# Fewer scatters beside the last attention unit, and another pace of sums, roots and page copies in an expert layer

## The chip, the core and the metric

The kernel runs on one core of a Trainium2 chip. A core has TensorE (matrix products), VectorE, ScalarE, GpSimd and SyncE, each with its own queue of instructions, and 16 DMA engines. The metric is the device time of one execution in microseconds (us), median of three runs.

## The reference

Input x is 4 batches of 1024 tokens with 128 features. First comes causal attention with 16 heads of 8 features, with a layer norm over each head's queries and keys, a residual and a layer norm. Then comes a mixture of experts:

```python
logits = x @ router_w.T + expert_bias                     # 160 experts
probs = sigmoid(logits)
top_w, top_idx = top_k(probs, 8)
top_w = 2.5 * top_w / (sum(top_w) + 1e-9)
routed = sum over the 8 chosen e of top_w[e] * silu(x @ w_gate[e].T) @ w_down[e].T
shared = silu(x @ w_gate_shared.T) @ w_down_shared.T
out = layernorm(x + routed + shared)
```

`w_gate` is 64 x 128 per expert and `w_down` 128 x 64. The whole is in float32 to the reference's precision.

## The kernel before, in words

The program is three blocks, one after the other: `project` (queries, keys, values), `attend`, and `finish` (the expert layer). At a block's end each engine drains its work, and none starts the next block until all have done so.

`attend` has 16 units, (batch b, group g of four heads), each of 40 tiles numbered k. Beside the tiles of batch b runs the routing of batch b-1: its attention output is projected, normed and scored, the eight experts of a token are picked, and each token's row gets a place in a list that is sorted by expert. GpSimd then scatters the rows to those places in DRAM with indirect DMAs (`route.scatter`, line 597, 128 rows each, 64 for a batch). `scatter_at` says which scatter goes to which tile k of a unit; there are up to 22 slots a unit, `K_SCATTER`. Eight of them lie in tiles 0 to 17, and 14 in tiles 24 to 37. Scatters that find no slot in `attend` are done at the start of `finish`, three of them ahead of the root of chunk 6, three ahead of that of chunk 7, and the others behind (a chunk is 512 tokens, a tile of tokens 128; 8 chunks, 32 tiles). At a unit's end with g >= 2 GpSimd adds a bias to the residual of the next chunk (line 579).

`finish` first routes batch 3 and turns the experts' weights so that they lie in SBUF as `w_all`. Then comes its loop over `NS` = 152 steps, 38 a batch: two "own" steps (the shared expert on 512 tokens each) and 36 steps of 8 pages. A page is 64 rows of one expert. Step n of a page kind:

- SyncE loads `xg` (512 rows of the sorted list, 256 KB) three steps ahead and stores `y` (the results, 256 KB) two steps behind;
- VectorE (`stage`, line 1808) copies the weights of 7 pages to `w_st`, each from the place in `w_all` that a register names, and ScalarE (`stage`, line 1743) copies those of the eighth;
- TensorE turns `xg` (line 2007), multiplies step n-1 by the gate weights (line 1977), which waits for both engines' copies, and step n-2 by the down weights (line 1997);
- ScalarE copies the turned rows (line 1779), applies silu (line 1784) and copies the result to `y` (line 1790).

When all results of a batch are stored, GpSimd gathers them back, in the tokens' order (`gather(t)`, line 1687): tile t of 128 tokens takes 8 indirect DMAs into `rows`, a ring of three slots, so that gather t waits for the sums of tile t-3. VectorE sums tile t (`add_up`, lines 1834 to 1851) in five pieces: four with two scaled additions each, and one with the last addition and the statistics. `pieces_at` spreads the pieces of the first 24 tiles over the steps; they stand in VectorE's queue behind that step's copies. The pieces of one batch's tiles go beside the steps of the next batch, and the last 8 tiles are summed after the loop. When a chunk's four tiles are summed, GpSimd computes the roots (`take_root2`, lines 1692 and 1694), VectorE scales the chunk (`scale`, line 1860) and SyncE stores it (`store_out`). `own`, the buffer in which a chunk is summed, has four slots; `load_own(c)` fills one with the residual and shared expert, and waits for the store of chunk c-4. `own_at` and `out_at` say at which steps SyncE does this:

```python
for t in range(TILES):
    ...
    gather(t)
    if t % CT == 0 and t:
        take_root2(t // CT - 1)
```

Of the kernel before, what the change touches and what calls it, by code (L numbers as in the profile page):

```python
# [888 lines left out]
def attend(nc, sem, passed, loads, qk_stored, cst, v_all, q6, k6, o_ring, route, weights):  # L889
# [4 lines left out]
    with ctx:  # L894
# [137 lines left out]
        rows_at = {c: k for k, c in K_ROWS.items()}  # L1032
        for b in range(1, BATCH):
            for g in range(GROUPS):
                for k in K_SCATTER:
                    chunks = CPB if g == 3 else sum(k > rows_at[c] + 1 for c in range(CPB)) if g == 2 else 0
                    if n < CT * TOPK * (CPB * (b - 1) + chunks):
                        scatter_at[b, g, k] = n
                        n += 1
# [453 lines left out]
def finish(nc, sem, passed, cst, sgT, sdT, o_ring, m, route, weights, out):  # L1493
# [3 lines left out]
    with ctx:  # L1497
# [58 lines left out]
        owns = [sum(step[0] == "own" for step in steps[:n]) for n in range(NS + 1)]  # L1556
        XG, Y, WST = len(xg), len(y), len(w_st)
        AHEAD = XG - 1
        ACT_PAGES = 1
        DVE_PAGES = PAGES - ACT_PAGES  # L1560

        xg_loaded = [sem(f"xg_loaded{n}") for n in range(XG)]
        xg_turned = sem("xg_turned")
# [19 lines left out]


        PIECES = 5
        pieces_at = [[] for _ in range(NS + 10)]
        for at in range((TILES - KT) * PIECES):
            b, i = at // (KT * PIECES), at % (KT * PIECES)
            pieces_at[B_STEPS * (b + 1) + 9 + i * B_STEPS // (KT * PIECES)].append((at // PIECES, at % PIECES))
        own_at = {}  # L1590
        for n, pieces in enumerate(pieces_at):
            for t_, piece in pieces:
                if t_ % CT == 0 and piece == 0:
                    own_at[n - 4] = t_ // CT
        out_at = {n + 12: c for n, c in own_at.items() if c}

        def made(eng, n):
            if steps[n][0] == "own":
# [6 lines left out]
        @block.sync  # L1605
        def _(sp):
            def load(n):
                step = steps[n]
                if n >= XG:
                    sp.wait_ge(xg_turned, n - XG + 1)  # L1610
                    if steps[n - XG][0] == "own":
                        made(sp, n - XG)
                if step[0] == "own":
                    if step[1] in C:
                        sp.wait_ge(m.x1_stored[step[1]], 16)
                    sp.dma_start(xg[n % XG][:, :, :].rearrange("p a e -> p (a e)"), m.x1[step[1]]).then_inc(xg_loaded[n % XG], 16)
                else:
                    if step[2] == 0:
                        for k in range(CPB):
                            sp.wait_ge(m.scattered[CPB * step[1] + k], SCATTERED)  # L1620
                    sp.dma_start(xg[n % XG][:, :, :], m.xs[step[1]][FIRST + step[2] * CH:FIRST + (step[2] + 1) * CH, :].rearrange("(p a) e -> p a e", p=P)
                                 ).then_inc(xg_loaded[n % XG], 16)

            def store(n):
                step = steps[n]
                made(sp, n)
                if step[0] == "own":
                    sp.dma_start(m.own[step[1]], y[n % Y][:, :, :].rearrange("p a e -> p (a e)")).then_inc(y_stored[n % Y], 16)
                else:
                    sp.dma_start(m.ys[step[1]][FIRST + step[2] * CH:FIRST + (step[2] + 1) * CH, :].rearrange("(p a) e -> p a e", p=P), y[n % Y][:, :, :]  # L1630
                                 ).then_inc(y_stored[n % Y], 16)

            def load_own(c):
                if c < 2 * CPB:
                    sp.wait_ge(m.scattered[c + 2 * CPB], SCATTERED)
                    sp.wait_ge(m.x1_stored[c + 2 * CPB], 16)
                n = steps.index(("own", c))
                sp.wait_ge(y_stored[n % Y], 16 * (n // Y + 1))
                if c >= 2 * CPB:
                    sp.wait_ge(out_stored[c % (2 * CPB)], 16 * (c // (2 * CPB)))  # L1640
                sp.dma_start(own[c % (2 * CPB)].rearrange("p a e -> p (a e)"), m.own[c]).then_inc(own_loaded[c % (2 * CPB)], 16)

            def store_out(c):
                sp.wait_ge(fin_ready, c + 1)
                sp.dma_start(out[c * CH:(c + 1) * CH, :].rearrange("(a p) e -> p a e", p=P), own[c % (2 * CPB)]
                             ).then_inc(out_stored[c % (2 * CPB)], 16)

            for n in range(weights.BUFS, weights.BUFS + 2):
                weights.load(sp, n)
            for c in C:  # L1650
                route.store_x1(sp, c)
            for n in range(weights.BUFS + 2, W_LOADS):
                weights.load(sp, n)
            route.store_te(sp, BATCH - 1)
            sp.wait_ge(route_done, 1)
            sp.wait_ge(m.te_moved, 16 * BATCH)
            for b in range(BATCH):
                sp.dma_start(te_row[b], m.te[b].rearrange("(o p) a -> o (p a)", o=1)[:, 0:PAGES_B]).then_inc(te_loaded, 16)

            sp.wait_ge(w_turned, W_STEPS + 1)  # L1660
            for n in range(AHEAD):
                load(n)
            for n in range(NS):
                if n + AHEAD < NS:
                    load(n + AHEAD)
                if n >= 2:
                    store(n - 2)
                if n in own_at:
                    load_own(own_at[n])
                if n in out_at:  # L1670
                    store_out(out_at[n] - 1)
            for n in range(NS - 2, NS):
                store(n)
            for c in C:
                load_own(c)
            for c in range(C[0] - 1, CHUNKS):
                store_out(c)
            for n in range(2 * CPB):
                sp.wait_ge(out_stored[n], 16 * (CHUNKS // (2 * CPB)))

        @block.gpsimd
        def _(pool):
# [22 lines left out]
            for t in range(TILES):  # L1705
                if t % KT == 0:
                    last = B_STEPS * (t // KT + 1)
                    for n in range(Y):
                        pool.wait_ge(y_stored[n], 16 * len(range(n, last, Y)))
                gather(t)  # L1710
                if t % CT == 0 and t:
                    take_root2(t // CT - 1)
            take_root2(CHUNKS - 1)
            for c in range(CHUNKS):
# [1 line left out]

        @block.scalar
        def _(act):
            expert_of = act.alloc_register("late_expert")

            def keep_w(n):
                turned, of = ps_w[n % 2], slice(n * W_EXP, (n + 1) * W_EXP)
# [10 lines left out]
            def stage(n):  # L1733
                if n >= NS or steps[n][0] == "own":
                    return
                b, i = steps[n][1:]
                if i == 0:
                    act.wait_ge(te_loaded, 16 * BATCH)
                act.reg_load(expert_of, te_row[b][0:1, PAGES * i + DVE_PAGES:PAGES * (i + 1)])
                if n >= WST:  # L1740
                    act.wait_ge(downed, n - WST + 1)
                e = act.snap(expert_of, min_val=0, max_val=EXPERTS)
                act.copy(w_st[n % WST][:, PAGES - 1, :], w_upper[:, bass.ds(e, 1), :].rearrange("p o w -> p (o w)")
                         ).then_inc(staged_too, 1)

            act.copy(w_all[:, EXPERTS, 0:INTER], sgT[:, :])
            keep_w_to(0, 2)
# [46 lines left out]
        def _(dve):  # L1794
# [3 lines left out]
            def stage(n):  # L1798
                b, i = steps[n][1:]
                if i == 0:  # L1800
                    dve.wait_ge(te_loaded, 16 * BATCH)
                dve.reg_load(experts_of, te_row[b][0:1, PAGES * i:PAGES * (i + 1)])  # L1802
                if n >= WST:
                    dve.wait_ge(downed, n - WST + 1)
                for q in range(DVE_PAGES):
                    e = dve.snap(experts_of[q], min_val=0, max_val=EXPERTS)  # L1806
                    of = w_upper if q % CT // 2 else w_all
                    done = nc.vector.tensor_scalar(w_st[n % WST][:, q, :], of[:, bass.ds(e, 1), :].rearrange("p o w -> p (o w)"),  # L1808
                                                   1.0, None, ALU.mult)
                done.then_inc(staged, 1)  # L1810
# [78 lines left out]
            for n in range(NS + 2):  # L1889
                if n < NS and steps[n][0] != "own":  # L1890
                    stage(n)
                if n >= 2 and steps[n - 2][0] == "own":
                    add_own(n - 2)
                for t, piece in pieces_at[n]:
                    if t % CT == 1 and piece == 0 and t > CT:
                        scale(t // CT - 1)
                    add_up(t, piece)
            for n in range(NS + 2, len(pieces_at)):
                for t, piece in pieces_at[n]:
                    if t % CT == 1 and piece == 0 and t > CT:  # L1900
                        scale(t // CT - 1)
                    add_up(t, piece)
            for t in range(TILES - KT, TILES):
                for piece in range(PIECES):
                    add_up(t, piece)
                if t % CT == 1:
                    scale(t // CT - 1)
            scale(CHUNKS - 1)
            for r in experts_of:
                dve.free_register(r)  # L1910
# [145 lines left out]
```

## Time and profile before

| | |
|---|---|
| median of three runs | 1261.31 us (1260.69 to 1267.53) |
| the profiled execution's own time | 1260.1 us |
| its span, first to last instruction | 1258.4 us |
| busy: TensorE, VectorE, ScalarE, GpSimd | 945.1, 855.4, 696.6, 653.3 us |
| mean granted TensorE clock | 0.877 |

Times in the profile count from the span's start. PE is TensorE, DVE VectorE, ACT ScalarE, POOL GpSimd, SP SyncE; a q behind the name is the engine's queue. "Idle before" is an engine's idle time ahead of an instruction, with what ended it in brackets; "issue" is idle time in which nothing that the profile shows was waited for. `attend` runs from 99 to 722 us, the steps of `finish` from 787 to 1158, and its last eight tiles from 1165 on.

### The profile page before, as it was taken

The page shows a single profiled execution, that of the slowest core. Times are in us where ns is not written, and L with a number is a line of the kernel's source. Part 1 is how long each engine was busy: PE and PEld are TensorE (multiplying, and loading weights), DVE is VectorE, ACT ScalarE, POOL GpSimd, SP SyncE. Part 2 cuts the span into 40 slices and gives each one's busy share as a digit, 9 for nine tenths or more (in the row PEclk, how much of TensorE's full clock was granted, in tenths as well). Part 3 has the DMA queues.
Part 4 walks back from the last instruction along what each step waited for, and adds up shares of the span by engine and source line. Part 5 has one row for each costly group of instructions (what it writes and reads, how often), then busy time and mean ns, then how long its engine had stood idle before and what let it go on. Part 6 is the DMA issues. An engine that isn't in the chain of part 4 may idle for free. (4 is left out here: it accounts for less than half of the span.)

```text
span 1258.4 us, 30847 instructions
## 1 busy us (share of the span) xinstructions
PE 945.1 (75%) x10577; PEld 529.4 (42%) x10577; DVE 855.4 (68%) x2641; ACT 696.6 (55%) x1486; POOL 653.3 (52%) x735
## 2 busy tenths in 40 slices
PE   6726999998999889999896487899888687786000
PEld 3302444443443443344431165667666565564000
DVE  1767888778898788877881054675786786876323
ACT  3630466666556556565655367787766575675000
POOL 5100121221158761777527567761776766767775
PEclk9975699999989899898997789999988898999555
DMA  4672233333314343432334078897877797886211
GB/s 137 218 226 100 85 107 106 115 131 114 106 49 162 141 143 106 135 131 101 135 112 137 32 199 213 276 297 267 282 263 250 233 294 214 276 277 209 72 50 54
DMA packets 152821, 206.23 MB, mean 164 GB/s; under 512 B 44791, under 2 KB 76253, under 8 KB 152669
## 3 DMA queue, kind: packets, MB, share of 16 engines
q1 hardware_dynamic: 134876, 166.50, 40.6%
q0 software_dynamic: 17792, 37.78, 9.9%
q8 instruction: 85, 1.39, 0.5%
q14 instruction: 68, 0.55, 0.2%
HBM read 89.64 MB, written 114.30 MB: 162 GB/s over the span
## 5 line engine op out<-in xcount | busy, mean ns | idle before, releaser
L1223 DVE TENSOR_REDUCE top<-ps_top 128x1 f32<-128x512 f32 (+1 forms) x512 | 305.7, 650 | 69.2 <-PE ps_top L1360 51.1
L1170 ACT ACTIVATE prob<-ps_s 128x512 f32<-128x512 f32 (+1 forms) x512 | 260.9, 577 | 133.3 <-PE ps_s L1377 84.8
L1687 POOL DMA_INDIRECT rows<-expert_out,idx x256 | 261.8, 1023 | 114.6 <-issue 74.8
L597 POOL DMA_INDIRECT expert_in<-x_ring,idx x256 | 249.9, 976 | 82.1 <-issue 68.0
L1360 PE MATMUL ps_top<-k,q 56*128 56x512 bf16 (+3 forms) x768 | 230.3, 358 | 45.3 <-DVEq L1330 31.2
L1808 DVE TENSOR_SCALAR late<-w_all 128x192 f32 x1008 | 206.2, 273 | 73.9 <-issue 51.4
L1377 PE MATMUL ps_s<-q,k 56*128 56x512 bf16 (+3 forms) x768 | 203.8, 346 | 10.1 <-ACT prob L1170 4.2
L1393 PE MATMUL ps_o<-prob,v_now 128*32 128x512 f32 (+3 forms) x1536 | 176.9, 534 | 21.9 <-POOL prob L1128 16.8
L1128 POOL TENSOR_SCALAR_AFFINE_SELECT prob<-prob 128x512 f32<-128x512 f32 x128 | 81.5, 648 | 186.2 <-ACT prob L1170 127.6
L1977 PE MATMUL bank<-late 128*64 128x64 f32 x2304 | 105.8, 238 | 48.6 <-DVE late L1808 40.6
L2007 PE MATMUL bank<-cst,xg 128*128 128x128 f32 x608 | 106.5, 300 | 25.5 <-DMA xg<-expert_in 21.9
L1377 PEld LDWEIGHTS ps_s<-q,k 56*128 56x128 bf16 x768 | 56.3, 95 | 161.6 <-ACT prob L1170 65.4
L1977 PEld LDWEIGHTS bank<-late 128*64 128x64 f32 x2304 | 86.7, 147 | 77.0 <-issue 59.9
L1363 PE MATMUL ps_top<-causal,pick 64*128 64x128 bf16 x512 | 105.9, 231 | 0.0
L1360 PEld LDWEIGHTS ps_top<-k,q 56*128 56x128 bf16 x768 | 65.8, 96 | 94.1 <-DVE top L1223 51.4
L1997 PE MATMUL ps_d<-late 64*64 64x128 f32 x2304 | 104.7, 297 | 0.0
L1790 ACT COPY y<-ps_d 128x512 f32<-128x512 f32 x144 | 84.4, 586 | 34.9 <-PE ps_d L1997 33.2
L1779 ACT COPY late<-bank 128x512 f32<-128x512 f32 x152 | 88.9, 585 | 21.5 <-PE bank L2007 21.1
L1834 DVE SCALAR_TENSOR_TENSOR x_ring<-rows,w_top,x_ring 128x128 f32<-128x128 f32 x128 | 44.1, 344 | 82.3 <-DMA rows<-expert_out,idx 82.2
L1364 PE MATMUL ps_top<-causal,pick 64*128 64x64 bf16 x512 | 94.1, 198 | 0.0
L2007 PEld LDWEIGHTS bank<-cst,xg 128*128 128x128 f32 x608 | 68.0, 148 | 56.0 <-DMA xg<-expert_in 30.0
L1784 ACT ACTIVATE late<-bank 128x256 f32<-128x256 f32 x152 | 58.9, 387 | 50.0 <-PE bank L1977 46.2
(221 smaller groups left out, 1233.6 us busy)
## 6 DMA issues: line engine op xcount, KB each, us to landing
expert_in<-zeros SPq DMA_DIRECT2D x16, 2304.0 KB, 10.9
xg<-expert_in SPq DMA_DIRECT2D x144, 256.0 KB
expert_out<-y SPq DMA_DIRECT2D x144, 256.0 KB
q<-q_split SPq DMA_DIRECT2D x32, 224.0 KB
k<-k_split SPq DMA_DIRECT2D x32, 224.0 KB
expert_in<-x_ring,idx POOLq DMA_INDIRECT x256, 2.2
rows<-expert_out,idx POOLq DMA_INDIRECT x256
q_split<-part SPq DMA_DIRECT2D x8, 384.0 KB, 2.6
```

The costliest lines, as they stand in the source:

```text
L597: pool.indirect_dma_start(m.xs[c // CPB], bass.IndirectOffsetOnAxis(ap=m.idx[:, t, k:k + 1], axis=0), m.x1_ring[:, c % (2 * CPB), t % CT, ...
L1170: act.activation(prob[:, slot + heads[0], 0:n], bank[:, 0:n], ACT.Exp).then_inc(prob_ready, 1)
L1223: nc.vector.reduce_max(top[:, heads[0], cols[0]:cols[0] + 1], scored, AX.X).then_inc(top_taken, 1)
L1360: done = nc.tensor.matmul(bank[:, end - w:end], q6[g][half, h // 2, i * P:(i + 1) * P], k6[g][half, h // 2, j0:j0 + w], start=True, stop=n ...
L1363: nc.tensor.matmul(bank[:, end - P:end], pick[rows, 0, :], causal[rows, :], start=False, stop=False)
L1377: done = nc.tensor.matmul(bank[:, at * n:(at + 1) * n], k6[g][half, h // 2, j * P:(j + 1) * P], q6[g][half, h // 2, (c + 1) * CH - n:(c + ...
L1393: done = nc.tensor.matmul(ps_o[VPAD * h:VPAD * (h + 1), CH - n:CH], v_now[g % 2][:, j, VW * h:VW * h + VPAD], prob[:, (GH * m + h) % PROBS ...
L1687: pool.indirect_dma_start(rows[t % 3][:, k, :], None, m.ys[t // KT], bass.IndirectOffsetOnAxis(ap=m.idx[:, t, k:k + 1], axis=0)).then_inc( ...
L1808: done = nc.vector.tensor_scalar(w_st[n % WST][:, q, :], of[:, bass.ds(e, 1), :].rearrange("p o w -> p (o w)"), 1.0, None, ALU.mult)
L1977: done = nc.tensor.matmul(ps_h[n % 2][a // 2 * INTER:(a // 2 + 1) * INTER, cols], w_st[n % WST][:, CT * h + a, GATE_AT[a // 2]:GATE_AT[a / ...
L1997: done = nc.tensor.matmul(ps_d[n % 2][h * PAGE:(h + 1) * PAGE, a // 2, cols], hT[n % 2][rows_, tokens], w_st[n % WST][rows_, CT * h + a, D ...
L2007: done = nc.tensor.transpose(ps_xT[n % 2][:, a * P:(a + 1) * P], xg[n % XG][:, a, :], cst[:, C_ID:C_ID + P])
```

## The change

1. In the last unit (b = 3, g = 3) only the first eight slots of `K_SCATTER` are used. The other 14 scatters go to the start of `finish`, behind the two roots.
2. `take_root2(c)` follows the gather of tile 4c+6 (before: 4c+4), and `scale(c)` precedes the sums of tile 4c+7 (before: 4c+5); after the loop it likewise stands ahead of a tile.
3. The 120 pieces of sums in the loop start at step 50 (before: 47) and go on at 41 steps for each 40 pieces, without a new start at each batch (before: 38 steps for each 40). What is left at the loop's end follows there.
4. `store_out(c-1)` comes 24 steps behind `load_own(c)` (before: 12). At the end chunk 3 is stored ahead of the loads of chunks 6 and 7, and 4 to 7 behind.
5. From step 38 on, in every even step, ScalarE copies the weights of two pages and VectorE of six.

```diff
-                for k in K_SCATTER:
+                for k in K_SCATTER[:8] if (b, g) == (BATCH - 1, GROUPS - 1) else K_SCATTER:
...
-        ACT_PAGES = 1
-        DVE_PAGES = PAGES - ACT_PAGES
+        dve_pages = [PAGES - 1 if n < B_STEPS or n % 2 else PAGES - 2 for n in range(NS)]
...
-        pieces_at = [[] for _ in range(NS + 10)]
+        pieces_at = [[] for _ in range(NS + 30)]
         for at in range((TILES - KT) * PIECES):
-            b, i = at // (KT * PIECES), at % (KT * PIECES)
-            pieces_at[B_STEPS * (b + 1) + 9 + i * B_STEPS // (KT * PIECES)].append((at // PIECES, at % PIECES))
+            pieces_at[B_STEPS + 12 + at * (B_STEPS + 3) // (KT * PIECES)].append((at // PIECES, at % PIECES))
...
-        out_at = {n + 12: c for n, c in own_at.items() if c}
+        out_at = {n + 24: c for n, c in own_at.items() if c}
...
-            for c in C:
-                load_own(c)
-            for c in range(C[0] - 1, CHUNKS):
+            in_loop = sum(n < NS for n in out_at)
+            for c in range(in_loop, C[0] - 2):
+                store_out(c)
+            load_own(C[0])
+            load_own(C[1])
+            for c in range(C[0] - 2, CHUNKS):
                 store_out(c)
...
-                if t % CT == 0 and t:
+                if t % CT == 2 and t > CT:
                     take_root2(t // CT - 1)
...
-            expert_of = act.alloc_register("late_expert")
+            experts_of = [act.alloc_register(f"late_expert{q}") for q in range(2)]
...
-                act.reg_load(expert_of, te_row[b][0:1, PAGES * i + DVE_PAGES:PAGES * (i + 1)])
+                first = dve_pages[n]
+                act.reg_load(experts_of[:PAGES - first], te_row[b][0:1, PAGES * i + first:PAGES * (i + 1)])
                 if n >= WST:
                     act.wait_ge(downed, n - WST + 1)
-                e = act.snap(expert_of, min_val=0, max_val=EXPERTS)
-                act.copy(w_st[n % WST][:, PAGES - 1, :], w_upper[:, bass.ds(e, 1), :].rearrange("p o w -> p (o w)")
-                         ).then_inc(staged_too, 1)
+                for q in range(first, PAGES):
+                    e = act.snap(experts_of[q - first], min_val=0, max_val=EXPERTS)
+                    done = act.copy(w_st[n % WST][:, q, :], w_upper[:, bass.ds(e, 1), :].rearrange("p o w -> p (o w)"))
+                done.then_inc(staged_too, 1)
...
-                for q in range(DVE_PAGES):
+                for q in range(dve_pages[n]):
...
-                    if t % CT == 1 and piece == 0 and t > CT:
+                    if t % CT == 3 and piece == 0 and t > CT:
                         scale(t // CT - 1)
                     add_up(t, piece)
...
             for t in range(TILES - KT, TILES):
+                if t % CT == 3:
+                    scale(t // CT - 1)
                 for piece in range(PIECES):
                     add_up(t, piece)
-                if t % CT == 1:
-                    scale(t // CT - 1)
```

## Rows read from the trace of the kernel before

**Rows 1.** busy us by stage: PE, PEld, DVE, ACT, POOL; clock, DMA share, GB/s

```profile
787.00:864.00 77.00, 70.10 (x1277) 52.54 (x1276) 52.42 (x247) 61.34 (x144) 45.23 (x47) 0.96 0.86 287
864.00:958.00 94.00, 78.36 (x1329) 59.32 (x1330) 70.12 (x328) 63.60 (x149) 64.40 (x61) 0.89 0.80 260
958.00:1058.00 100.00, 76.57 (x1330) 57.94 (x1330) 74.54 (x347) 64.03 (x149) 70.73 (x68) 0.91 0.79 254
1058.00:1158.00 100.00, 75.07 (x1328) 56.62 (x1327) 76.07 (x351) 64.64 (x150) 68.30 (x70) 0.95 0.79 253
```

**Rows 2.** who waited for whom, 862 to 1158: us in total, times, longest

```profile
PE bank L1977 <- DVE late L1808: 39.6, 28, 5.3
...
POOL rows L1687 <- DMA expert_out<-y: 37.0, 3, 27.9
...
DVE x_ring L1834 <- DMA rows<-expert_out,idx: 21.1, 9, 3.9
...
POOL o_ring L1692 <- DVEq L1854: 15.1, 5, 5.6
...
PE bank L1977 <- ACT late L1743: 0.5, 1, 0.5
```

**Rows 3.** GpSimd in order of time: start, us, what, idle before it

```profile
874.35 1.00 POOL L1687 DMA_INDIRECT rows<-expert_out,idx  x1 [27.93 <-DMA expert_out<-y]
...
1130.05 0.24 POOL L1692 TENSOR_SCALAR o_ring<-o_ring 128x4 f32<-128x4 f32 x1 [5.63 <-DVEq L1854]
...
1165.16 0.94 POOL L1687 DMA_INDIRECT rows<-expert_out,idx  x1 [1.82 <-DMA expert_out<-y]
...
1246.88 0.94 POOL L1687 DMA_INDIRECT rows<-expert_out,idx  x1 [0.30 <-issue]
...
1253.10 1.04 POOL L1694 TENSOR_TENSOR o_ring<-o_ring,power 128x4 f32<-128x4 f32 x1
```

**Rows 4.** end of the attention block: median ns in the middle, start us

```profile
L894 POOLq DRAIN  x1: 21425/21425/21425, 700.2 to 700.2; - x1
...
L894 DVEq DRAIN  x1: 328/328/328, 706.2 to 706.2; - x1
```

**Rows 5.** around that block's end, in order of time

```profile
694.70 0.97 POOL L597 DMA_INDIRECT expert_in<-x_ring,idx  x1 [0.15 <-issue]
...
711.12 0.96 POOL L597 DMA_INDIRECT expert_in<-x_ring,idx  x1 [0.30 <-issue]
712.10 1.27 POOL L579 TENSOR_TENSOR late<-late,bo_row 128x512 f32<-128x512 f32 x1
...
721.91 0.66 PE L1920 MATMUL bank<-cst,rows 128*128 128x128 f32 x2 [16.06 <-PEq L894]
...
727.74 0.38 PE L1920 MATMUL bank<-cst,rows 128*128 128x128 f32 x2
```

**Rows 6.** GpSimd's drains at the other two blocks' ends, and its next work

```profile
L134 POOLq DRAIN  x1: 4496/4496/4496, 48.2 to 48.2; - x1
...
99.11 0.92 POOL L1107 MEMSET v_now<- 128x472 f32 x2 [49.81 <-POOLq L134]
...
L1497 POOLq DRAIN  x1: 4595/4595/4595, 1253.5 to 1253.5; - x1
```

**Rows 7.** GpSimd's last scatter

```profile
845.46 0.96 POOL L597 DMA_INDIRECT expert_in<-x_ring,idx  x1 [0.30 <-issue]
```

**Rows 8.** VectorE's work by line, 958 to 1058: busy us, mean ns | idle before

```profile
L1808 DVE TENSOR_SCALAR late<-w_all 128x192 f32 x252 | 50.9, 270 | 12.5 <-issue 9.4 <-PE ps_d L1997 3.0
L1834 DVE SCALAR_TENSOR_TENSOR x_ring<-rows,w_top,x_ring 128x128 f32<-128x128 f32 x30 | 10.3, 343 | 7.7 <-DMA rows<-expert_out,idx 7.7
```

**Rows 9.** ScalarE's page copy by line, 862 to 1158

```profile
L1743 ACT COPY late<-w_all 128x192 f32 x109 | 38.6, 354 | 8.9 <-issue 7.6
```

**Rows 10.** the gathers' busy time in two stretches (busy us, clock, DMA share, GB/s)

```profile
958.00:1058.00 100.00, 68.03 (x64) 0.91 0.79 254
...
1165.00:1248.00 83.00, 60.88 (x64) 0.50 0.21 60
```

More of the change, by code:

```diff
@@ L1899, in _ @@
                 for t, piece in pieces_at[n]:
-                    if t % CT == 1 and piece == 0 and t > CT:
+                    if t % CT == 3 and piece == 0 and t > CT:
                         scale(t // CT - 1)
```

## The prediction

> **What bounds the kernel now.** I read the table of busy time by stage first, to see which stage changes. The reader should see that after the first batch of expert steps (787 to 864 us) no engine is full: TensorE was busy 70.10 of 77 us in that first batch, but only 75 to 78 of 94 to 100 us in each of the next three, and VectorE 70 to 76 [rows 1]. So the steps of batches 1 to 3 wait for each other. The list of waits over 862 to 1158 us says for what. GpSimd waited 15.1 us for mean and variance (five roots) and 37.0 for results to be stored, of which 27.9 is the start; VectorE waited 21.1 us for gathered rows; TensorE waited 39.6 us for VectorE's weight copies, but 0.5 for ScalarE's [rows 2].
>
> Read together this is a ring. GpSimd gathers a tile's rows; before every fourth tile it computes a root that needs a sum VectorE has only just reached; that holds the next gather back, then VectorE stands at the next tile's rows, and its weight copies, queued behind that sum, hold up TensorE. In GpSimd's order of time the gathers run from 874.35 to 1246.88 + 0.94 = 1247.8 us, and what follows (last sum, root, scale, store) takes 10.6 us to the end [rows 3]. In those 373.5 us GpSimd idles 15.1 (roots) + 37.0 − 27.9 = 9.1 (two stores) + 1.8 (third store, 1165.16) = 26.0 us [rows 2, 3]; everything else is its own work. GpSimd's gathers set the end.
>
> The other place is the end of the attention block. VectorE's drain ends at 706.2 + 0.33 = 706.5 us, but GpSimd's at 700.2 + 21.43 = 721.6, and only behind that do all engines go on [rows 4]. In order of time, 14 scatters stand in between (694.70 to 712.08), then the bias sum, which ends at 713.37; TensorE's next matmul is at 721.91 after 16.06 us idle [rows 5].
>
> **The change, part by part.**
>
> *Fewer scatters beside the last unit.* Eight of 22 stay; the 14 go to the start of the next block. GpSimd then does its bias sum at 694.70 and is done at about 696.0. Its drain ended 721.6 − 713.4 = 8.2 us after its last work here, and at the other two block ends 48.2 + 4.50 − 49.3 = 3.4 us (49.3 being 99.11 − 49.81) and 1253.5 + 4.60 − 1254.1 = 4.0 us after it [rows 3, 4, 6]. The drain's new end is thus 699.4 to 704.2, either way before VectorE's 706.5 [rows 4]. The block ends then: 721.6 − 706.5 = **−15.1 us**. If the 8.2 us were a fixed cost of any block end, counted from the last engine, the gain would be 713.4 − 706.5 = 6.9; the two drains of 3.4 and 4.0, hidden or ending with the program, speak against that, so I take 15.1 and keep 6.9 for the range.
>
> What is moved: 14 scatters at about 1.26 us (694.70 to 712.08, with gaps of 0.30) are 17.7 us more of GpSimd's queue in the next block. They go ahead of batch 3's scatters, but behind the three, and again three, that precede the two roots, so the routing isn't touched. GpSimd finished its scatters at 845.5 + 1.0 and then stood idle 27.9 us until the first gather [rows 3, 7]: the 17.7 fit, with 10 us to spare. Their 0.9 MB fall into the last steps of batch 0, where 287 GB/s were moved [rows 1]: 3.2 us if all of it is in the way, 0 if none; I take **+1**.
>
> TensorE after the wait ran two turns in 0.66 us, later in 0.38 [rows 5], a granted half clock against full. A handful of such pairs may be saved: 0 to 2 us, I take **−1**.
>
> *Roots two tiles later.* A root now follows gather 4c+6, which itself has waited for the sums of tile 4c+3. Its own wait of 15.1 us in five goes, and the wait of VectorE for the rows behind it. The scale that needs it moves along, from tile 4c+5 to tile 4c+7; those rows are gathered behind the root anyway, so it costs nothing, in the tail too (there no root waited before). SyncE stores chunk c−1 24 steps after the load of chunk c instead of 12; the load that reuses the slot, of chunk c+3, comes some 61 steps after that of c, so it still finds the slot stored; at the end it stores one chunk more before the last two loads. Those loads are wanted when the first tail tile has landed, ten us on; without that cover a store would cost under 4.2 us (1254.1 to 1258.4) [rows 3].
>
> *Sums at five steps a tile.* 120 pieces start at step 50 instead of 47 and take 41 steps per eight tiles instead of 38. A step then has one piece, where two steps of 38 had two. After the last step 18 pieces remain instead of 7, and they run unpaced, twice 0.343 us or less a piece, some 3.4 us a tile [rows 8]. The ring of rows has three slots, so a gather waits for the sums of three tiles before; the later start gives VectorE landed rows, and the three slots give GpSimd about one tile's lead.
>
> *A page for ScalarE.* In every other step from 38 on VectorE copies six pages. A copy is 50.9 / 252 = 0.20 us of VectorE [rows 8]; 18 a batch: 3.6 us. ScalarE's copy takes 0.354 us [rows 9]; ScalarE was busy 61.34 of 77 us in batch 0 and 64.03 of 100 in batch 2 [rows 1], so 18 × 0.354 = 6.4 us more leave it under VectorE, if the steps take 84 or more.
>
> **Can the loop keep up with GpSimd?** GpSimd: 64 gathers were 68.03 us busy within batch 2 and 60.88 in the tail [rows 10]; with 64 gaps of 0.30 and two roots of 1.3 (82.7 in the tail less 60.9 + 19.2, halved) that is 68.0 + 19.2 + 2.6 = 89.8 us per eight tiles. VectorE: the 100 us of batch 2 less 7.7 waiting for rows, less 3.6 for pages, less three pieces (of the 40) at 0.69 = 2.1, give 86.6 per 38 steps [rows 1, 8], or 93.4 per 41 steps, eight tiles. So VectorE is 3.6 us slower per eight tiles, some 11 us over the 24 tiles in the loop, about the one tile's lead that the ring gives. The results of a batch are stored every 86.6 us against GpSimd's 89.8, so its store waits go as well. I leave 3 of the 26.0 us idle: **−23 us** (bounds 0 and −26; nearest to the upper, since each of the eight waits named has its reason removed).
>
> Sum: 1258.4 − 15.1 − 23 + 1 − 1 = 1220.3 us of span. This execution took 1260.1, 1.7 more than its span, and the median of the runs is 1.2 above it: **1223 us**, 3.0% faster. Half a percent, 6 us, is about what a measurement here can tell from no change.
>
> **Rivals.**
>
> *The steps stay slow.* If steps take 95 us a batch (VectorE's other gaps, or loads: 254 GB/s over 100 us become some 300 over 85, above batch 0's 287), GpSimd waits for each batch's stores and only 874.35 + 3 × 95 = 1159.4 against 1165.16 is gained: 1261.3 − 15.1 − 5.8 = 1240. For it: batch 0, with no sums, took 77 us [rows 1], so little below 87 is to be had. Against it: VectorE's 21.1 us for rows and GpSimd's 15.1 for roots [rows 2] are each other's cause and go together.
>
> *The block end gains only 6.9 or nothing,* the loop as forecast: 1231 to 1238.
>
> *Slower: ScalarE's second copy lies on the step's path.* Place: gate of the even steps, three times 18. Price: 54 × 0.354 = 19.1 us, and since the sums are tied to steps, tile 23's gather, held for tile 20, falls behind the last step: 8 × 1.25 = 10 us more on GpSimd's tail. 1261.3 − 15.1 + 19.1 + 10 = 1275. It decides when ScalarE reaches the gate later than VectorE, which was 0.5 us against 39.6 [rows 2].
>
> The Trainium skill (Perfetto Trace Analysis, Optimizing Scalar/DVE Operations) weighs such a move the other way: work that VectorE does in a fast mode goes faster there, and handing some to ScalarE may make sense if VectorE is saturated. The rows agree on the first (0.20 against 0.354 us) and put VectorE at 74.54 of 100 us. Read strictly, the pages would then bring nothing: 90.2 us per 38 steps and 97.3 per eight tiles, 7.5 more than GpSimd's, 22 over the loop, half of it past the ring's lead, and the time would be 1234. I give that 0.1, within the slow steps.
>
> *No change*: the drain is kept by something else and the loop idles as before: 1258 to 1261.
>
> **Numbers.** Forecast 0.62 (its own range 1213 to 1233), slow steps 0.20, block end short 0.08, no change 0.05, slower 0.05. Range 1210 (all 26 us, half the dearer gathers) to 1244 (only the block end gains), leaving out some 0.15. Faster 0.90, same 0.05, slower 0.05.
>
> **What would show it.** After: GpSimd's drain ends before VectorE's and the next block's first matmul stands near 707; scatters end near 849, the first gather near 859; the five root waits are gone; gathers follow each other to some 1210; VectorE's wait for rows is under 8 us. Wrong: xT copies still 95 us a batch apart, gathers waiting for sums or stores by over 15 us, or TensorE waiting for ScalarE's copies.

## The result, and the profile after

| | before | after |
|---|---|---|
| median of four runs each | 1263.25 us (1260.69 to 1267.53) | 1227.01 us (1219.12 to 1234.57) |
| ratio, 95% interval | | 0.9709 [0.9634, 0.9784] |
| the profiled execution's own time | 1260.1 us | 1223.15 us |
| its span | 1258.4 us | 1221.4 us |

The kernel became 2.9% faster; 1223 us was forecast. In what follows a run's ratio is to runs of the kernel before on the same chip. Some executions are disturbed ones, longer at a lower clock: the ratios leave them out, while the times beside them are medians of all, and of e11, e12 and e14, whose profiled execution was one, only the times are used.

**The block end.** These are the two drains of the kernel after, with their median ns in the middle and their start; they answer to [rows 4].

```profile
L894 POOLq DRAIN  x1: 9003/9003/9003, 701.3 to 701.3; - x1
...
L894 DVEq DRAIN  x1: 330/330/330, 713.6 to 713.6; - x1
```

GpSimd's drain now ends at 701.3 + 9.0 = 710.3 us, before VectorE's at 713.9. It is no longer the last. The next block's first work starts 0.3 us after VectorE's last, where it had been 15.4, and TensorE starts 0.95 us after its own last work, in order of time (compare [rows 5], 16.06 us):

```profile
714.18 0.41 PE L1925 MATMUL bank<-cst,rows 128*128 128x128 f32 x2 [0.95 <-PEq L894]
...
714.87 0.38 PE L1925 MATMUL bank<-cst,rows 128*128 128x128 f32 x2
```

The first pair takes 0.41 us and a later one 0.38, so the engine came to the block without the 0.66 us that a pair took after the wait before. The granted clock agrees: it was 0.50 from 721.9 to 726.1 us before, behind TensorE's idle time of 16 us, and 1.00 from 714 to 718 us after. GpSimd in order of time, kernel after, answers to [rows 3, 5, 7]:

```profile
701.89 1.28 POOL L579 TENSOR_TENSOR late<-late,bo_row 128x512 f32<-128x512 f32 x1
714.79 0.98 POOL L597 DMA_INDIRECT expert_in<-x_ring,idx  x1 [11.62 <-POOLq L894]
...
854.60 0.96 POOL L597 DMA_INDIRECT expert_in<-x_ring,idx  x1 [0.31 <-issue]
866.35 1.00 POOL L1690 DMA_INDIRECT rows<-expert_out,idx  x1 [10.79 <-DMA expert_out<-y]
...
950.50 0.94 POOL L1690 DMA_INDIRECT rows<-expert_out,idx  x1 [1.73 <-DMA expert_out<-y]
...
1128.33 0.94 POOL L1690 DMA_INDIRECT rows<-expert_out,idx  x1 [0.30 <-issue]
...
1210.04 0.94 POOL L1690 DMA_INDIRECT rows<-expert_out,idx  x1 [0.30 <-issue]
1215.83 0.23 POOL L1695 TENSOR_SCALAR o_ring<-o_ring 128x4 f32<-128x4 f32 x1 [4.84 <-DVEq L1859]
```

The scatters end at 855.6 instead of 846.4 us, and GpSimd still stands idle for 10.79 us before the first gather: the moved scatters lie in what was an idle time of 27.93 us. From the block's first matmul to the first gather it is 866.4 − 714.2 = 152.2 us, before 874.4 − 721.9 = 152.5. In the loop the only wait of a microsecond or more for stored results is that of 1.73 us, no root has waited (the one at 1215.83 is the last, behind the loop), and the last gather ends at 1211.0.

**The loop.** Who waited for whom, kernel after, 850 to 1125 us (us in total, times, longest), answers to [rows 2]:

```profile
PE bank L2012 <- DMA xg<-expert_in: 22.6, 29, 2.5
...
POOL rows L1690 <- DMA expert_out<-y: 12.5, 2, 10.8
...
PE bank L1982 <- DVE late L1813: 9.7, 20, 0.9
...
DVE x_ring L1839 <- DMA rows<-expert_out,idx: 4.4, 1, 4.4
...
POOL rows L1690 <- DVE o_ring L1842: 2.3, 3, 1.2
...
PE bank L1982 <- ACT late L1748: 1.7, 3, 0.6
```

The 12.5 us hold the start (10.8). The five root waits are gone; VectorE's 21.1 us for rows are 4.4, and TensorE's 39.6 us for VectorE's copies 9.7. For ScalarE's pages TensorE waited 1.7 us. The largest of these waits is now TensorE's for the loads of `xg`, 22.6 us, where it was 15.3 before.

A batch of steps, from ScalarE's first copy of turned rows to the next batch's first (in the third batch to its last copy, 37 steps), takes 85.0, 83.2 and 81.2 us, and took 94.0, 100.0 and 97.9 before. By stage (busy of PE, PEld, DVE, ACT, POOL; clock, DMA share, GB/s), it answers to [rows 1]:

```profile
787.00:856.00 69.00, 61.84 (x1192) 47.24 (x1192) 48.75 (x227) 56.61 (x134) 52.09 (x55) 1.00 0.95 315
856.00:940.00 84.00, 72.01 (x1324) 54.51 (x1324) 63.24 (x291) 64.93 (x165) 56.47 (x59) 0.96 0.87 286
940.00:1028.00 88.00, 75.22 (x1404) 56.25 (x1396) 73.25 (x338) 70.14 (x174) 66.39 (x67) 1.00 0.92 304
1028.00:1115.00 87.00, 70.24 (x1312) 53.19 (x1310) 74.39 (x339) 64.66 (x164) 67.42 (x66) 0.96 0.89 287
```

VectorE's share rose from 74.54 of 100 to 73.25 of 88 us, and the DMA engines moved up to 304 GB/s beside the gathers, where it was 253 to 260 before. The durations of the work itself stayed, in VectorE's copies and sums of 940 to 1028 us ([rows 8]: 270 and 343 ns) and ScalarE's pages of 856 to 1115 ([rows 9]: 354 ns):

```profile
L1813 DVE TENSOR_SCALAR late<-w_all 128x192 f32 x240 | 49.4, 272 | 10.6 <-issue 7.5 <-PE ps_d L2002 2.0 <-DVE o_ring L1856 0.9
L1839 DVE SCALAR_TENSOR_TENSOR x_ring<-rows,w_top,x_ring 128x128 f32<-128x128 f32 x32 | 10.8, 338 | 0.0
...
L1748 ACT COPY late<-w_all 128x192 f32 x162 | 52.2, 354 | 21.8 <-issue 18.6 <-PE ps_d L1995 1.9
```

The gathers' own busy time did not quite stay. Kernel after, up to the tail's first gather and in the tail ([rows 10] have the tail's 60.88 before; up to there the gathers were busy 200.89 us):

```profile
866.00:1128.00 262.00, 193.38 (x192) 0.95 0.88 287
1128.00:1212.00 84.00, 60.88 (x65) 0.50 0.20 57
```

**Where the 37.0 us of span came from.** Five stretches make it up. Attention's last VectorE work ended at 713.9 instead of 706.5, in code that is the same: +7.4. The gap from there to the next block's first work went from 15.4 to 0.3: −15.1. From there to the first gather −0.3. From the first gather's start to the last one's end 344.6 instead of 373.5: −28.8, of which GpSimd's idle time for roots, stores and sums is −22.0 (26.6 to 4.6) and the gathers' busy time −7.5. Behind the last gather −0.1. (Each is rounded by itself.)

### The profile page after: what moved, and what is told of

Its sections match the earlier page's. It is cut to its first block and busy times, and to the rows that moved or that the text cites. A ratio compares the mean times of both kernels' runs of the same rounds, so it can differ in the third digit from the quotient of the medians.

```text
span 1221.4 us, 30847 instructions
## 1 busy us (share of the span) xinstructions
PE 934.9 (77%) x10577; PEld 516.9 (42%) x10577; DVE 848.2 (69%) x2587; ACT 703.2 (58%) x1540; POOL 647.5 (53%) x735
## 5 line engine op out<-in xcount | busy, mean ns | idle before, releaser
L1690 POOL DMA_INDIRECT rows<-expert_out,idx x256 | 254.3, 993 | 90.6 <-issue 74.7
L1813 DVE TENSOR_SCALAR late<-w_all 128x192 f32 x954 | 199.7, 276 | 70.7 <-issue 52.8
L1394 PE MATMUL ps_o<-prob,v_now 128*32 128x512 f32 (+3 forms) x1536 | 179.9, 543 | 22.7 <-POOL prob L1129 17.6
L2012 PE MATMUL bank<-cst,xg 128*128 128x128 f32 x608 | 101.7, 291 | 31.9 <-DMA xg<-expert_in 28.5
L1982 PE MATMUL bank<-late 128*64 128x64 f32 x2304 | 100.4, 230 | 15.2 <-DVE late L1813 10.6
L2002 PE MATMUL ps_d<-late 64*64 64x128 f32 x2304 | 99.9, 285 | 0.0
L1982 PEld LDWEIGHTS bank<-late 128*64 128x64 f32 x2304 | 81.4, 139 | 42.0 <-issue 35.2
L1784 ACT COPY late<-bank 128x512 f32<-128x512 f32 x152 | 88.8, 584 | 17.0 <-PE bank L2012 16.6
L1795 ACT COPY y<-ps_d 128x512 f32<-128x512 f32 x144 | 84.6, 588 | 20.1 <-PE ps_d L2002 18.8
L2012 PEld LDWEIGHTS bank<-cst,xg 128*128 128x128 f32 x608 | 64.8, 142 | 61.6 <-DMA xg<-expert_in 42.0
L1173 ACT ACTIVATE prob<-ps_s 128x256 f32<-128x256 f32 (+1 forms) x128 | 57.4, 495 | 48.4 <-PE ps_s L1378 48.3
```

The source lines that it names most:

```text
L1394: done = nc.tensor.matmul(ps_o[VPAD * h:VPAD * (h + 1), CH - n:CH], v_now[g % 2][:, j, VW * h:VW * h + VPAD], prob[:, (GH * m + h) % PROBS ...
L1690: pool.indirect_dma_start(rows[t % 3][:, k, :], None, m.ys[t // KT], bass.IndirectOffsetOnAxis(ap=m.idx[:, t, k:k + 1], axis=0)).then_inc( ...
L1982: done = nc.tensor.matmul(ps_h[n % 2][a // 2 * INTER:(a // 2 + 1) * INTER, cols], w_st[n % WST][:, CT * h + a, GATE_AT[a // 2]:GATE_AT[a / ...
L2002: done = nc.tensor.matmul(ps_d[n % 2][h * PAGE:(h + 1) * PAGE, a // 2, cols], hT[n % 2][rows_, tokens], w_st[n % WST][rows_, CT * h + a, D ...
L2012: done = nc.tensor.transpose(ps_xT[n % 2][:, a * P:(a + 1) * P], xg[n % XG][:, a, :], cst[:, C_ID:C_ID + P])
```

## The experiments

Each is one edit of the kernel before or of the kernel after. The ratios are to the kernel before.

**e1: the scatters alone** (kernel before).

```diff
-                for k in K_SCATTER:
+                for k in K_SCATTER[:8] if (b, g) == (BATCH - 1, GROUPS - 1) else K_SCATTER:
```

> Kernel before with only the scatter part of the change (8 of 22 slots used in the last unit). Theory A (the block ends when GpSimd's drain ends, and the drain follows its last scatter): the block end moves some 15 us ahead to VectorE's own drain; the loop keeps its root waits of about 15 us and store waits of about 11; 1263 - 15 = 1248 us. Theory B (some 7 to 8 us of a block end are fixed, counted from the last engine): 1256. Theory C (the 14 scatters come back later, as GpSimd starts gathering late): 1260 to 1266, and the first gather follows a scatter without idle time.

Measured: 1251.41 us, 0.9919 [0.9874, 0.9965]. The two drains of this run:

```profile
L894 POOLq DRAIN  x1: 8993/8993/8993, 698.0 to 698.0; - x1
...
L894 DVEq DRAIN  x1: 330/330/330, 711.6 to 711.6; - x1
```

The next block starts 0.3 us behind VectorE's last work. By its time alone (10 us, interval 4 to 16) a gain of 7 and one of 15 could not be told apart; the gap in the trace tells them apart, for 15.1. The first gather still came after 11.8 us of idle time, so the moved scatters did not make GpSimd late for it, and the loop kept its waits (roots 14.1 us).

**e2: the change without the scatters** (kernel after, 22 slots in every unit).

```diff
-                for k in K_SCATTER[:8] if (b, g) == (BATCH - 1, GROUPS - 1) else K_SCATTER:
+                for k in K_SCATTER:
```

> Changed kernel with all 22 slots used in the last unit again, so only the loop's parts are left. Theory A: the block end is back at the drain of GpSimd some 8 us behind its last work, the loop keeps its gain of 22 to 29 us; 1227 + 15 = 1242 us. Theory C: within 3 us of the changed kernel, 1227.

Measured: 1240.37 us, 0.9809 [0.9755, 0.9863], 1.0% above the change. The drains:

```profile
L894 POOLq DRAIN  x1: 21428/21428/21428, 703.6 to 703.6; - x1
...
L894 DVEq DRAIN  x1: 330/330/330, 709.6 to 709.6; - x1
```

GpSimd's drain ends at 725.0 us, again the last, and the gap is 15.4. So it is in all eleven traces used here: 0.3 us where the scatters are moved, 15.4 or 15.5 where they aren't. This part is independent of what follows. Its loop shows at the same time how far single traces vary: with the change's loop it took 354.8 us from first to last gather, not 344.6, and its gathers were busy 261.1 us, not 254.3.

**e3 and e14: the change without ScalarE's second page.**

```diff
-        dve_pages = [PAGES - 1 if n < B_STEPS or n % 2 else PAGES - 2 for n in range(NS)]
+        dve_pages = [PAGES - 1 for n in range(NS)]
```

> Changed kernel with VectorE copying seven pages in every step again. Theory A (roots and pace undo the ring of waits; the page is a trim): 38 steps take 3.6 us longer on VectorE where it is the slower one, GpSimd waits for sums or stores by 3 to 11 us more; 1230 to 1238 us. Theory B (the page that ScalarE took is what lets VectorE keep up): most of the loop's gain is lost, 1245 or more. Theory C (VectorE was not saturated, so the page brings nothing): 1227 within 3.

> Changed kernel with seven pages on VectorE in every step, on the same chip as the changed kernel. Theory A (with late roots and the new pace GpSimd has a lead that covers the 3.6 us a batch): within 3 us of the changed kernel, 0.971 to 0.973. Theory B (the page is needed by its 3.6 us a batch): 0.976 or more.

Measured: e3 1229.48 us, 0.9723 [0.9661, 0.9784]; e14 1228.69 us, 0.9688 [0.9635, 0.9741]. The page brings nothing that can be told from none here. Its marks are in the trace all the same. Waits of e3, 855 to 1165 us:

```profile
DVE x_ring L1839 <- DMA rows<-expert_out,idx: 25.3, 4, 7.5
...
PE bank L1982 <- DVE late L1813: 17.9, 30, 1.6
...
POOL rows L1690 <- DVE o_ring L1842: 4.7, 6, 1.5
```

TensorE waits longer for VectorE's copies (17.9 us), the steps take 84.2, 88.8 and 84.6 us a batch instead of 85.0, 83.2 and 81.2, and gathers wait twice as long for sums (4.7 against 2.3). The steps stay below the 89.8 us that the prediction had worked out for GpSimd's eight tiles.

**e4: the change with the roots where they were.**

```diff
-                if t % CT == 2 and t > CT:
+                if t % CT == 0 and t:
```

> Changed kernel with each root behind the gather of tile 4c+4 again, the scales left where the change puts them. Theory A: GpSimd stands before a root until tile 4c+3 is summed, and VectorE is now about one tile behind the gathers, so five waits of 5 to 12 us come back, 25 to 50 us on GpSimd, of which part is hidden in the ring; 1240 to 1265 us. Theory B (the pace alone undid the waits): under 5 us of root waits, 1227 to 1232.

Measured: 1237.28 us, 0.9816 [0.9762, 0.987], 1.1% above the change. The roots' waits are back (855 to 1165 us), and behind them VectorE's for rows:

```profile
DVE x_ring L1839 <- DMA rows<-expert_out,idx: 44.8, 10, 9.8
...
POOL o_ring L1695 <- DVEq L1859: 19.3, 5, 8.3
```

That direction had been expected; the size had not: 19.3 us of root waits, where I had looked for 25 to 50, and a time below the 1240 to 1265 us that went with them.

**e5 and e13: the change with the old pace of sums.**

```diff
-            pieces_at[B_STEPS + 12 + at * (B_STEPS + 3) // (KT * PIECES)].append((at // PIECES, at % PIECES))
+            b, i = at // (KT * PIECES), at % (KT * PIECES)
+            pieces_at[B_STEPS * (b + 1) + 9 + i * B_STEPS // (KT * PIECES)].append((at // PIECES, at % PIECES))
```

> Changed kernel with the sums at the old pace (from step 47, 38 steps for 40 pieces, a new start at each batch). Theory A (roots and pace work together: the late root takes away GpSimd's wait, the slower pace gives VectorE rows that have landed): the root waits stay away (under 2 us in the loop), but VectorE waits for rows by 10 us or more again in the loop and GpSimd for stores by 3 to 10; 1231 to 1240 us. Theory B (late roots alone undid the ring of waits): 1227 within 3.

> Changed kernel with the sums at the old pace, on the same chip as the changed kernel. Theory A (by the trace of its first run GpSimd idles some 7 us more than in the changed kernel, for stores): 0.975 to 0.978, 1231 to 1235. Theory B (by its first median): 0.971, 1227.

Measured: e5 1227.01 us, 0.9718 [0.9627, 0.9809]; e13 1232.91 us, 0.9713 [0.9653, 0.9773]. No difference from the change. The waits of e13, 855 to 1165 us:

```profile
DVE x_ring L1840 <- DMA rows<-expert_out,idx: 34.4, 11, 6.9
PE bank L1983 <- DVE late L1814: 22.3, 28, 2.4
...
POOL rows L1691 <- DMA expert_out<-y: 13.6, 3, 8.2
```

The steps are slower than with the new pace (89.0, 90.3 and 86.9 us a batch in this run, 91.6, 91.2 and 92.2 in e5), and VectorE waits 34.4 us for rows. But GpSimd, whose gathers set the end, loses 13.6 − 8.2 = 5.4 us to stores (11.3 in e5) and 1.2 to sums, and no root waits. From first to last gather e5's trace has 354.5 us and e13's 347.8, against 344.6; e2 had 354.8 with the change's own loop, so single traces don't rank these, and the medians are level.

**e6: the pages alone** (kernel before, with the `dve_pages` of the change and ScalarE's loop over two pages).

> Kernel before with only the page part: ScalarE copies two pages in every even step from 38 on. Theory A (the waits of the ring set the steps, so a shorter VectorE stage only makes VectorE wait longer for rows): 1260 to 1265 us, VectorE's wait for rows up by 3 us or more. Theory B (VectorE is the bound of the steps): 3 x 3.6 = 11 us less, 1252. Theory C (ScalarE's second copy lies on the path): up to 19 us more, 1282.

Measured: 1259.73 us, 0.9922 [0.9881, 0.9963]. By its ratio, 10 us, it stands nearer the second theory than the first, and VectorE's wait for rows (20.9 us) did not grow as the first had it. The gain is not in GpSimd's waits:

```profile
POOL rows L1686 <- DMA expert_out<-y: 39.3, 4, 28.2
...
POOL o_ring L1691 <- DVEq L1855: 13.0, 3, 5.0
```

With 39.3 − 28.2 = 11.1 and 13.0 us, GpSimd idled nearly as in [rows 2, 3]. The steps took 88.9, 97.8 and 97.4 us a batch, and in this run's gathers there was less time, 191.87 us against 200.89 up to the tail:

```profile
884.00:1167.50 283.50, 191.87 (x192) 0.93 0.83 265
```

**e9: the late roots alone** (kernel before, with the change's places of roots, scales and stores).

```diff
-                if t % CT == 0 and t:
+                if t % CT == 2 and t > CT:
...
-        out_at = {n + 12: c for n, c in own_at.items() if c}
+        out_at = {n + 24: c for n, c in own_at.items() if c}
...
-                    if t % CT == 1 and piece == 0 and t > CT:
+                    if t % CT == 3 and piece == 0 and t > CT:
```

> Kernel before with only the roots and scales two tiles later (and the stores that follow them); old pace, seven pages, 22 scatter slots. Theory A: the 15 us of root waits go, and some of VectorE's wait for rows with them; GpSimd then reaches the batch's end sooner and waits for stores instead, by 5 us more; 1263 - 10 = 1253 us (1248 to 1256). Theory B (the roots matter only together with the pace): 1260 or more.

Measured: 1251.9 us, 0.9893 [0.983, 0.9957]. No root waits in this run's loop, and GpSimd's idle time falls from 26.6 to 12.2 us, nearly all of it for stored results (36.6 − 25.2 = 11.4). Waits, 855 to 1165 us:

```profile
POOL rows L1691 <- DMA expert_out<-y: 36.6, 3, 25.2
...
PE bank L1983 <- DVE late L1814: 31.8, 24, 5.1
DVE x_ring L1840 <- DMA rows<-expert_out,idx: 21.7, 6, 6.1
```

**e10: the pace alone** (kernel before, with the new `pieces_at` and the change's order of stores at the end; a chunk stored 14 steps behind the load).

> Kernel before with only the new pace of the sums (from step 50, 41 steps for 40 pieces; stores 14 steps behind the loads); roots behind the gather of tile 4c+4, seven pages, 22 scatter slots. Theory A: VectorE has landed rows more often, but each root waits longer for its sum, 20 us or more in all, so that about 10 us are gained: 1249 to 1257. Theory B (pace alone does it): 1240 to 1244. Theory C (the lag alone makes GpSimd's root waits worse than the rows' waits were): 1263 or more.

Measured: 1261.03 us, 0.9958 [0.9915, 1.0002]; the 1249 to 1257 us of the first theory were missed. The waits, 855 to 1165 us, say why:

```profile
POOL o_ring L1695 <- DVEq L1859: 30.5, 5, 13.4
POOL rows L1690 <- DMA expert_out<-y: 25.5, 2, 25.2
```

Behind the first gather the stores hold nothing up any more (0.3 us instead of 10.9), but the roots, in their old place, now wait for sums that come later, and hold up 30.5 us instead of 15.1. The wait has changed its name.

**e11 and e12: the change without page and without pace, and the change again.**

> Changed kernel without both the page part and the new pace, so with late roots and moved scatters alone. Theory A (page and pace can stand for each other: either keeps GpSimd from waiting for stores): the root waits stay away, but GpSimd waits for stores by 10 us or more in the loop, as with the late roots alone; 0.981 of the kernel before, about 1240 us. Theory B (page and pace bring nothing that lasts): 0.971, 1227.

> The changed kernel unaltered, on the same chip and against the same runs as the other three. 0.971 of the kernel before, 1227 us; in its trace no root waits in the loop and under 6 us of waits for stores and sums on GpSimd after the first gather.

Measured, on the same chip as e13 and e14: e11 1235.91 us, 0.9731 [0.9673, 0.9789]; e12 1233.04 us, 0.9703 [0.9648, 0.9758]. Scatters and late roots alone give the change within 0.3%, less than half an interval. The 0.981 that stood for page and pace being needed lies outside; what is left for the two together is 0.3%, with an uncertainty of some 0.8 (the half intervals 0.58 and 0.55, added as squares). A second pair, e2 against e9, both without the moved scatters, gives page and pace 0.8%, with an uncertainty of 0.8 as well (0.54 and 0.64). So they bring little, and up to some 1% isn't excluded.

| | scatters | late roots | page | pace | ratio |
|---|---|---|---|---|---|
| e1 | x | | | | 0.9919 |
| e9 | | x | | | 0.9893 |
| e6 | | | x | | 0.9922 |
| e10 | | | | x | 0.9958 |
| e11 | x | x | | | 0.9731 |
| e2 | | x | x | x | 0.9809 |
| e4 | x | scales and stores | x | x | 0.9816 |
| e3, e14 | x | x | | x | 0.9723, 0.9688 |
| e5, e13 | x | x | x | | 0.9718, 0.9713 |
| change, e12 | x | x | x | x | 0.9709, 0.9703 |

The four parts alone multiply to 0.9919 × 0.9893 × 0.9922 × 0.9958 = 0.9695, about the change; yet page and pace, taken out of it one at a time or together, cost nothing that these runs can tell from none.

## Why the prediction held, and where it did not

**Block end, −15.1: shown.** The gap fell by 15.1 us, and e1 and e2 bear out its price in time (0.8 and 1.0%; 15.1 us would be 1.2, inside both intervals). GpSimd's drain ended 710.3 − 703.2 = 7.1 us after its last work (the bias sum, at 701.89 + 1.28), close to the 8.2 before: those microseconds are no cost of the block's end but run from GpSimd's last work, so they were hidden behind VectorE, which was done 10.7 us later. This is what the rival of 6.9 had denied.

**Scatters +1 and clock −1: the clock's shows, the sum can't be told.** The fourth pair of the block's first line begins 4.05 us behind the first (718.23, 714.18), where it began 5.83 behind it before (727.74, 721.91): the clock gave 1.8 us there. From block start to first gather it is 152.2 against 152.5 us, −0.3, but this stretch took 148.7 to 155.0 us in the six traces with moved scatters and 149.8 to 152.8 in the five others, so one us either way can't be read from it.

**Loop, −23: the size held, one step of its reasoning failed.** Idle time fell by 22.0 us in the profiled execution. The forecast had hung this on VectorE: only with the page would eight tiles cost it 93.4 us against GpSimd's 89.8; without it 97.3, 22 us too many over the loop, and the time would be 1234, which is 0.978 of 1261.31. The kernel without the page gave 0.9723 and 0.9688, the second with an interval that ends at 0.9741. The mis-sized term is how far VectorE falls behind GpSimd without the page: 7.5 us per eight tiles were worked out, over all 24 tiles. In e3's trace tiles 8 to 15 were summed in 94.8 us and gathered, waits included, in 91.5, which is 3.3 apart; in the change both took 88.9. Nor do all 24 tiles go at the steps' pace. The last step's rows are copied at 1111.4 us, and the 18 pieces left then run one after the other, so that tiles 20 and 21 took 3.4 and 3.1 us where the ones before took 11 to 14, and VectorE has caught up. So GpSimd's waits for sums came to 4.7 us in e3, against 2.3 in the change, where 11 past the ring's lead had been reckoned. VectorE's work itself was sized about right: the 38 steps of the second of e3's three batches took 88.8 us, and 90.2 had been worked out for them.

Late roots and moved scatters thus bring nearly all of the gain. Page and pace show in the rows, and in the time by no more than these runs leave open.

**The steps, 86.6 us a batch:** 85.0 and 83.2, and 81.2 for 37 steps. The rival of slow steps (95) wasn't reached in any kernel with late roots and moved scatters; even 91.6, 91.2 and 92.2 (e5) cost nothing that can be measured. Where slower steps begin to decide lies above that and wasn't tried.

**The slower rival, ScalarE on the step's path: refuted.** TensorE waited 1.7 us for L1748, in a kernel whose ScalarE had 70.14 of 88 us to do. The Trainium skill (Perfetto Trace Analysis, Optimizing Scalar/DVE Operations) says that such a move may make sense if VectorE is saturated. In the change, with VectorE at 73.25 of 88 us, nothing was gained that e3 and e14 could tell from none. On the kernel before, with 74.54 of 100, e6 gained 0.8%, whose cause is open (below).

**The milestones.** 707, 849 and 859 were forecast, 714.2, 855.6 and 866.4 found: attention ended 7.4 us later in this execution, and that is the whole of it. The end at 1221.4 fits the forecast of 1220.3 by luck, since two things not foreseen cancel in this trace, +7.4 of attention and −7.5 of the gathers' busy time. The forecast of the median, 1223 against 1227.01, doesn't hang on it.

**Still open: the gathers' busy time.** It was 252.8 to 256.3 us in the change, e4, e5, e6, e10 and e13, and 259.6 to 263.3 in the kernel before, e1, e2, e3 and e9. The difference lies in single long gathers: of the 192 up to the tail, 9 to 13 took more than 1.5 us in the first group and 15 to 20 in the second, while the others averaged 0.95 to 0.96 us in every trace. All with six pages but e2 are in the first group, all with seven but e10 in the second. Whether the page makes long gathers rarer, or executions differ, isn't settled; nor is whether page and pace bring up to a percent.

## What to carry to other kernels

At a block's end look at each engine's drain: work that holds one engine, and with it its drain, after all others are done belongs behind the block's end, if that engine is idle there. In a queue, put an instruction that needs another engine's result behind one that has waited for that result already; here this alone took 15 us of waits away. Find the queue that sets the end and compare the others with it per round: here VectorE lagged by 3.3 us per eight tiles (e3), a ring of three slots lay between, and relieving it changed the waits in the profile much more than the time.

## What the runs showed of the hardware

- At the attention block's end GpSimd's drain ended 8.25 us after its last work in all five traces with the scatters in their old place, and 7.11 us after it in all six with them moved, while the time since the last scatter went from 9.6 to 11.5 us. At the other two ends of the kernel before it was 3.4 and 4.0 us [rows 6]. What makes the difference isn't shown.
- The same attention code ended between 701.3 us (e10) and 716.1 us (e6) in different executions, so that 15 us of a single trace's span say nothing of the edit; compare stretches, not ends.
- Of the 192 gathers beside the steps 9 to 20 took 1.6 to 3.1 us in each trace, where the others averaged 0.95 to 0.96, as in the tail (0.95). Why is open.
